# Transformer decoder layer: both ends rearranged, the preparation's key and value steps interleaved, the feed-forward remainder in chunks of 512 tokens

**Profile.** The page is one execution under the profiler, slowest core; times in us unless marked ns, Lnnn a source line. Parts: engine busy times, 40 slices in busy tenths (PEclk is TensorE's granted clock), DMA queues, the critical chain, the costliest instruction groups (busy, mean ns, idle before and its releaser), DMA issues.

```text
span 579.4 us, 6951 instructions
## 1 busy us (share of the span) xinstructions
PE 448.3 (77%) x2365; PEld 267.8 (46%) x2365; DVE 442.1 (76%) x912; ACT 325.7 (56%) x492; POOL 262.9 (45%) x224
## 2 busy tenths in 40 slices
PE   0777898999889898999798996999995904712770
PEld 0656354555445544655255653655543601212660
DVE  3987577997998799998855575756865594997693
ACT  5454466556656647555755445464454643985564
POOL 5400298887857886673232377542222210006720
PEclk9856899999999999999798998899999865965695
DMA  8905000000010000104557245542352301000013
GB/s 239 352 1 182 1 2 1 2 0 1 0 38 1 1 0 1 34 4 145 96 89 122 66 94 109 104 84 66 79 106 60 81 15 37 1 0 0 1 37 110
DMA packets 84200, 34.19 MB, mean 59 GB/s; under 512 B 72640, under 2 KB 81985, under 8 KB 84164
## 3 DMA queue, kind: packets, MB, share of 16 engines
q1 hardware_dynamic: 84164, 33.74, 24.3%
HBM read 13.81 MB, written 2.10 MB: 27 GB/s over the span
## 4 chain that ended last, share of the span: by engine, by line
PE 33%; DVE 32%; ACT 15%; issue 10%; POOL 7%; DMA 3%; ACTq 0%; DVEq 0%; POOLq 0%
PE ps L1278 32%; DVE reg L795 13%; DVE reg L1054 3%; POOL reg L497 3%; ACT reg L679 2%; POOL reg L457 2%; DMA reg<-reg 2%; POOL reg L396 2%; DVE stats L801 2%; ACT reg L525 1%; ACT xres L775 1%; DVE xres L795 1%; ACT xres L595 1%; DVE reg L1200 1%; DVE reg L1222 1%
## 5 line engine op out<-in xcount | busy, mean ns | idle before, releaser
L1278 PE MATMUL ps<-reg 128*128 128x512 f16 (+2 forms) x892 | 206.2, 391 | 23.4 <-ACT reg L630 6.6
L1278 PEld LDWEIGHTS ps<-reg 128*128 128x128 f16 (+2 forms) x892 | 115.5, 132 | 111.9 <-ACT reg L647 9.3
L485 POOL TENSOR_TENSOR reg<-reg 128x1601 f16<-128x1601 f32 x16 | 51.9, 3241 | 112.5 <-ACT reg L685 112.5
L1278 PE MATMUL ps<-vals,reg 128*128 128x257 f16 (+1 forms) x624 | 82.5, 288 | 6.1 <-ACT reg L679 6.1
L1278 PE MATMUL ps<-keysT,reg 128*128 128x512 f16 (+2 forms) x320 | 69.9, 337 | 9.3 <-DVE xres L795 6.9
L1278 PEld LDWEIGHTS ps<-vals,reg 128*128 128x128 f16 (+1 forms) x624 | 62.2, 103 | 24.7 <-issue 10.0
L679 ACT ACTIVATE reg<-ps,reg 128x512 f32<-128x512 f32 x64 | 32.8, 596 | 67.3 <-DVE reg L792 67.3
L426 POOL TENSOR_SCALAR reg<-reg 128x512 f32<-128x512 f32 x64 | 39.5, 617 | 65.4 <-ACT reg L630 59.8
L795 DVE SCALAR_TENSOR_TENSOR reg<-ps,ffc,reg 128x511 f32<-128x511 f32 (+2 forms) x56 | 45.2, 822 | 29.2 <-ACT reg L581 22.3
L795 DVE SCALAR_TENSOR_TENSOR reg<-ps,reg 128x512 f32<-128x512 f32 x64 | 43.2, 676 | 18.3 <-issue 9.6
L1278 PE MATMUL ps<-reg,w1q 128*128 128x512 f16 (+1 forms) x160 | 35.5, 364 | 25.4 <-DMA reg<-reg 21.2
(11 more groups left out here) (164 smaller groups left out, 679.8 us busy)
## 6 DMA issues: line engine op xcount, KB each, us to landing
xres<-in_x SPq DMA_DIRECT2D x4, 512.0 KB, 5.5
out<-xres SPq DMA_DIRECT2D x4, 512.0 KB, 2.9
reg<-in_xw SPq DMA_DIRECT2D x1, 1280.0 KB, 7.6
xres<-in_ctx SPq DMA_DIRECT2D x1, 1152.0 KB
reg<-in_xT SPq DMA_DIRECT2D x2, 514.0 KB, 8.7
reg<-in_xT SPq DMA_DIRECT2D x2, 513.0 KB, 4.0
reg<-in_WkT SPq DMA_DIRECT2D x1, 1024.0 KB, 7.7
reg<-in_WvT SPq DMA_DIRECT2D x1, 1024.0 KB, 9.9
```

The lines of the kernel that those rows point to most:

```text
L485: eng.tensor_tensor(p16[:, b, 1, 0:TK], p32[:, b], p16[:, b, 0, 0:TK], ALU.subtract).then_inc(S["p_lo"], 1)
L1278: return eng.matmul(out_, lhsT, rhs, start=start, stop=stop, skip_group_check=loose)
```

**Timings so far.**

| | value |
|---|---|
| median of 3 runs | 576.42 us |
| the profiled execution, its own time | 581.17 us |
| its span | 579.4 us |
| mean granted TensorE clock | 0.889 |
| PE busy | 448.3 us (77%) |
| DVE busy | 442.1 us (76%) |
| ACT busy | 325.7 us (56%) |
| POOL busy | 262.9 us (45%) |
| DVE busy, 20 to 60 us | 34.1 of 40 us |
| PE busy, 20 to 60 us | 29.1 of 40 us |
| DVE busy, 480 to 580 us | 74.3 of 100 us |
| ACT busy, 480 to 580 us | 63.6 of 100 us |
| PE busy, 480 to 580 us | 46.0 of 100 us |
| granted clock, 30 to 40 us and 520 to 540 us | 0.50 |

**Task.**

```python
def layer(x, ctx_768, ...):                      # x 1x2048x256, ctx 1x1601x192
    x = _layernorm(x + _L0_attn_ref(x, ...))     # RWKV attention, 16 heads of 64
    x = _layernorm(x + _L0_xattn_ref(x, ctx_768, ...))
    return _layernorm(x + _L0_ffn_ref(x, ...))

def _L0_xattn_ref(modality1, modality2, ...):
    x1, x2 = layernorm(modality1, ln1_g, ln1_b), layernorm(modality2, ln2_g, ln2_b)
    q, k, v = x1 @ Wq + bq, x2 @ Wk + bk, x2 @ Wv + bv
    attn = softmax(einsum('bqe,bke->bqk', q, k) * scaling)
    return einsum('bqk,bke->bqe', attn, v) @ Wo + bo

def act_quant(x):                                # per token
    scale = 127.0 / clip(max(abs(x), axis=-1, keepdims=True), 1e-05)
    return clip(round(x * scale), -128, 127) / scale

def _L0_ffn_ref(x, w1, conv_w, conv_b, w2):      # 256 -> 1024 -> 256
    h = bit_linear(x, w1)                        # act_quant(x) times ternary w1
    h = depthwise_conv1d(h, conv_w, conv_b)      # 3 taps along the tokens
    return bit_linear(silu(h), w2)
```

**Patch.** In the preparation, biases go to TensorE as broadcast views of a column and no longer through copies; the value-weight product has its own semaphore; the scaling of `WKT` by a row moves behind the product; ScalarE normalises five of the thirteen context tiles; the first four value tiles come ahead of the last key group; and the first units of the main loop wait for the last value tiles, the loop's start no longer. In the remainder, every tile is 512 wide; maxima start from the first tile's absolute value and rotate through four slots; the last token of a chunk, whose convolution needs the next chunk, is done apart; SiLU and maxima of chunk 0 start inside the attention loop; chunks 0 and 1 are scaled, rounded and multiplied among the convolutions of chunks 2 and 3. The second normalisation's last inverse root is now found on VectorE alone.

```diff
 DECAY_ROWS = (0, 64, 96)
...
...
+        def tail_bank(j, c):
+            return (c if j == 2 else CT + 1 + c) % 4
+        def last_column(j):
+            return h2[:, j // 2, :, (j % 2) * CH + CH - 1]
+        def tokens(j):
+            return CH - 1 if j < NCH - 1 else CH
+        def running_max(j):
+            return max0[:, 0:tokens(j)] if j == 0 else ps[:, 4, 0:tokens(j)]
+        def abs_slot(j, c):
+            return slots[:, ((CT - 1) * j + c - 1) % 4, 0:tokens(j)]
...
+            eng.wait_ge(S["ctx_scale"], 1)
+            context_rows(range(4 * DVE_GROUPS, KT))
+            for g in range(KG):
+                context_twice(g)
+            eng.wait_ge(S["keys_one"], 2)
+            keys_high(0)
+            keys_high(1)
+            weight_high(0)
             eng.wait_ge(S["m_read"], 1)
             eng.activation(qkw[:, 0], m232, ACT.Copy).then_inc(S["m_hi"], 1)
+            keys_high(2)
+            for m in range(4):
+                values_high(m)
+            keys_high(3)
+            for m in range(4, KT):
+                values_high(m)
...
+            def silu_rows(j, c):
+                h, m = hidden(c, j)[:, 0:tokens(j)], CT * j + c
+                if j < NCH // 2:
+                    eng.wait_ge(S["hidden_read"], m + 1)
+                else:
+                    eng.wait_ge(S["c_conv"], m - 2 * CT + 1)
+                eng.activation(h, h, ACT.Silu).then_inc(S["silu_out"], 1)
+                eng.wait_ge(S["silu_out"], m + 1)
+                if c:
+                    before = (CT - 1) * j + c - 4
+                    if before > 0:
+                        eng.wait_ge(S["max_out"], before)
+                    eng.activation(abs_slot(j, c), h, ACT.Abs).then_inc(S["abs_out"], 1)
+                else:
+                    if j == 1:
+                        eng.wait_ge(S["hidden_read"], 2 * CT)
+                        eng.wait_ge(S["edge_read"], 1)
+                    elif j:
+                        eng.wait_ge(S["max_out"], (CT - 1) * j)
+                    eng.activation(running_max(j), h, ACT.Abs).then_inc(S["abs_out"], 1)
...
                 for q in range(KCH, 2 * KCH):
                     bank_step((n, q))
...
-                silu_a(c)
+                if n >= NT - 1:
+                    for c in ((0, 1), (2, 3, 4), (5, 6, 7))[n - NT + 1]:
+                        silu_rows(0, c)
+            silu_last(0)
+            for c in range(5):
+                silu_rows(1, c)
+            middle(2, 0)
+            middle(2, 1)
             xq_high()
-            silu_a(2)
-            for c in range(CT):
-                middle_b(c)
-                if c < 5:
-                    silu_a(c + 3)
-                else:
-                    silu_b(c - 5)
-            silu_b(3)
-            silu_b(4)
-            silu_b(5)
+            silu_last(1)
+            middle(2, 2)
+            middle(2, 3)
             scales_out(0)
-            silu_b(6)
-            silu_b(7)
-            scales_out(1)
...
+            for c in range(5, CT):
+                silu_rows(1, c)
+            for c in range(4):
+                silu_rows(2, c)
+                middle(2, c + 4)
+                if c == 1:
+                    scales_out(1)
             round_hidden(0)
+            for c in range(4, CT):
+                silu_rows(2, c)
+                if c == CT - 1:
+                    silu_last(2)
+                middle(3, c - 4)
+            silu_rows(3, 0)
+            scales_out(2)
             round_hidden(1)
-            scales_out(2)
-            scales_out(3)
+            middle(3, 4)
+            silu_rows(3, 1)
+            middle(3, 5)
+            silu_rows(3, 2)
+            middle(3, 6)
+            silu_rows(3, 3)
+            middle(3, 7)
+            for c in range(4, CT):
+                silu_rows(3, c)
             eng.preload_act_table_set("natural_log_exp_and_others")
             round_hidden(2)
+            rows_out(0)
+            scales_out(3)
+            rows_out(1)
...
+            rows_out(3)
...
                 w = lnw[:, which]
-                eng.wait_ge(S[seed], 2 * count_ + 2)
+                if seed:
+                    eng.wait_ge(S[seed], 2 * count_ + 2)
+                else:
+                    eng.wait_ge(S["x2_var"], NCH)
+                    bits, guess = w[:, 0, 0:n].bitcast(I32), w[:, 1, 0:n].bitcast(I32)
+                    then(ts(guess, bits, -0.5, ALU.mult, 1597463007.0, ALU.add))
+                    for _ in range(2):
+                        then(eng.tensor_tensor(w[:, 2, 0:n], w[:, 1, 0:n], w[:, 1, 0:n], ALU.mult))
...
-            for k in range(2):
-                last = eng.tensor_tensor(WKT[:, k], WKT[:, k], row_g2, ALU.mult)
-            for k in range(2):
-                eng.tensor_copy(bc[:, 1, k], BVX[:, k:k + 1].to_broadcast([P, P]))
-                last = eng.tensor_copy(bc[:, 2, k], B2[:, k:k + 1].to_broadcast([P, P]))
...
-            for k in range(2):
-                last = eng.tensor_copy(bc[:, 0, k], KB[:, k:k + 1].to_broadcast([P, P]))
-            last.then_inc(S["kq_ready"], 1)
+            eng.tensor_tensor(QB, ps[:, 0, 2:4], BQ, ALU.add).then_inc(S["kq_ready"], 1)
...
             moments(0, [ctx32[:, k, 0:D2] for k in range(KT)], "ctx_var")
-            weight_low(0, 1)
-            eng.wait_ge(S["m2_ps"], 1)
+            eng.wait_ge(S["wvo_ps"], 1)
...
+            stt(lnw[:, 0, 2, 0:KT], mv[:, 0, 0:KT, 0], -1.0, lnw[:, 0, 3, 0:KT], ALU.mult, ALU.mult).then_inc(S["ctx_scale"], 1)
+            for k in range(4 * DVE_GROUPS):
                 normalise(ctx32[:, k, 0:D2], ctx32[:, k, 0:D2], 0, k).then_inc(S["ctx_normed"], 1)
...
+            stt(wvw[up, 1, 1], vb16[up], ident32[up, DB:DB + 1], vbias[up], ALU.mult, ALU.add).then_inc(S["vb_ready"], 1)
+            keys_low(2)
+            weight_low(1, 2)
+            for m in range(2):
+                values_low(m)
             eng.wait_ge(S["m_read"], 2)
             eng.wait_ge(S["m_hi"], 1)
             eng.tensor_tensor(qkw[:, 1], m232, qkw[:, 0], ALU.subtract).then_inc(S["m_hi"], 1)
             eng.wait_ge(S["m_hi"], 2)
+            for m in range(2, 4):
+                values_low(m)
+            keys_low(3)
+            for m in range(4, KT):
+                values_low(m)
+            weight_low(2, 0)
...
+            def largest_hidden(j, c):
+                eng.wait_ge(S["abs_out"], CT * j + c + 1)
+                if c > 1:
+                    eng.wait_ge(S["max_out"], (CT - 1) * j + c - 1)
+                dst = running_max(j) if c < CT - 1 else hmax[:, j * CH:j * CH + tokens(j)]
...
                     z_low(j + 2)
+                if n >= NT:
+                    for c in ((1, 2, 3), (4, 5, 6))[n - NT]:
+                        largest_hidden(0, c)
+                if n == NT + 1:
+                    bank_step((n, KCH))
+                    bank_step((n, KCH + 2))
...
-            def max_b(c):
-                eng.wait_ge(S["b_abs"], c + 1)
-                if c:
-                    eng.wait_ge(S["b_max"], c)
...
+            def conv(j, c):
+                h, y, m = ps[:, tail_bank(j, c)], hidden(c, j), CT * (j - 2) + c
+                eng.wait_ge(S["c_mid"], m + 1)
+                stt(y[:, 1:CH], h[:, 0:CH - 1], ffc[:, c, 0:1], y[:, 1:CH], ALU.mult, ALU.add)
+                if j == 2:
+                    eng.tensor_copy(edge[:, 2, c:c + 1], h[:, CH - 1:CH])
+                then(stt(y[:, 0:1], edge[:, j - 1, c:c + 1], ffc[:, c, 0:1], y[:, 0:1], ALU.mult, ALU.add))
+                stt(y[:, 0:CH - 1], h[:, 1:CH], ffc[:, c, 2:3], y[:, 0:CH - 1], ALU.mult, ALU.add).then_inc(S["c_conv"], 1)
...
-            eng.wait_ge(S["hmax_zero"], 1)
+            largest_hidden(0, CT - 1)
+            largest_last(0)
+            bank_step((NT + 1, 2 * KCH - 1))
             eng.wait_ge(S["xq_hi"], TPC * (NCH - 1) + 1)
             eng.tensor_tensor(by_tiles(xqh[:, 1]), xq32, by_tiles(xqh[:, 0]), ALU.subtract).then_inc(S["xq_lo"], 1)
-            max_a(0)
-            max_a(1)
-            max_a(2)
-            for c in range(CT):
-                conv_b(c)
-                if c + 3 < CT:
-                    max_a(c + 3)
-            max_b(0)
             token_scales(0)
-            max_b(1)
+            for c in range(1, CT):
+                largest_hidden(1, c)
+            largest_last(1)
+            conv(2, 0)
+            conv(2, 1)
             token_scales(1)
-            for c in range(2, 6):
-                max_b(c)
-            scale_hidden(0)
-            scale_hidden(1)
-            for c in range(6, CT):
-                max_b(c)
+            conv(2, 2)
+            conv(2, 3)
+            for c in range(4, CT):
+                conv(2, c)
+                largest_hidden(2, c - 3)
+            third_edge()
+            for c in range(3):
+                conv(3, c)
+                largest_hidden(2, c + 5)
+            largest_last(2)
+            conv(3, 3)
             token_scales(2)
+            onto_residual(0)
```

(180 more changed lines are left out.)

186 lines of the change are left out of this document (85 added, 101 removed).

**Predicted.** The prediction took the serial preparation (first 60 us) and the feed-forward tail (last 100 us) to lie whole on the path. Its sum was 576.4 - 6 - 16 = 554.4, say 555 us, between 545 and 568.

**After the run.** The edit cost 0.66% of the run time.

| kernel | median us | runs | ratio to the kernel before, 95% interval |
|---|---|---|---|
| before | 576.71 | 20 | |
| changed | 581.23 | 20 | 1.0066 [1.0034, 1.0097] |

By 2% this is no difference; it is clear of noise all the same, and slower. The profiled execution of the changed kernel has a span of 577.3 us at a mean granted clock of 0.906 (before: 579.4 at 0.889), because it was one of the quick ones of its kernel (579.14 us, of 579.11 to 584.65) and the profiled one of before a slow one (581.17).

A forecast was written before the change was run, and what follows sets the result against it.

The forecast's parts named there:

- 6 us saved in the preparation: Serial preparation, first 60 us: own semaphore for four matmuls, six copies dropped, values between key groups; 6 us saved.
- 16 us in the tail: Feed-forward tail, last 100 us: first two chunks scaled and multiplied under the last two's convolutions; 16 us saved.
- VectorE waits out 24 matmuls for a product that four of them make, and transposes come before all values: Preparation: VectorE waits 8.06 us for 24 matmuls, though four feed the value weights; transposes precede all value products, 10.12 us.
- The last convolution pass comes some 15 us later.: Tail: the last convolution pass, at 517.87 before, comes some 15 us later, behind other chunks' maxima and two residuals.
- where the forecast had 2: Tail convolutions on VectorE: sixteen wide passes become thirty-two half as wide, with about 2 us of extra small steps.
- I estimate 30 us behind it: Kernel's end: 30 us behind the last convolution pass instead of 61.5: four maxima, one chunk's scaling, conversion, product and normalisation.
- GpSimd's 14.76 us and a conversion: Tail's serial end: twelve GpSimd scalings, 14.76 us, and a 3.62 us conversion no longer stand alone before the residuals.
- The slower way that the prediction named: Tail: handing sixteen 512-column tiles between ScalarE, VectorE and TensorE costs 1.5 us each, 24 us, giving 579 us; slower: 0.03.

**Why the prediction was wrong: the work before the last convolution was undercounted, and the serial end stayed.**

The prediction said 555 us (545 to 568), from 6 us saved in the preparation and 16 us in the tail. Measured were 581.23 us, against 576.71 before.

**The preparation: right in kind, undersized.** The step was "VectorE waits out 24 matmuls for a product that four of them make, and transposes come before all values". With the preparation's edits alone the kernel took 567.55 us against 576.68, 9.1 us less, where 6 were forecast. The first key product started 12.3 us earlier (49.40 against 61.70); about 3 us of that are lost again on the way to the tail.

**The tail: wrong, and the cause of the outcome.** 581.23 - 567.55 = 13.7 us slower instead of 16 faster. The new tail does not do less VectorE work; it takes as many busy microseconds from the quantised rows to the end (75.4 us, with the old tail 74.7 us) and puts steps that others wait for behind steps that nobody waits for. The granted clock did not differ (0.72, with the old tail 0.70). Two steps of the forecast failed.

*"The last convolution pass comes some 15 us later."* It came 32.0 us later (537.7 against 505.7 with the old tail behind the same preparation). The 15 us were fairly counted: two residuals with their statistics about 7.5, three rounds of token scales 5.0, more maxima 2.0, three scalings 1.8, together 16.3 us by the trace. What was left out or undersized:

- The order of the start, +6.4 us. VectorE's wait for ScalarE's conversion of the quantised rows grew from 1.2 to 7.6 us. The edge step (chunk 2's first columns times their weight, for the last token of chunk 1), 0.16 us long, stood behind 11 us of normalisation and quantisation in VectorE's queue; ScalarE stood 11.4 us for it and then had to make up five SiLU tiles before it reached the conversion. TensorE stood 19.4 us, but the old tail has 19.1 us of this too. With three VectorE steps moved ahead of the normalisation, and nothing else, the kernel took 576.42 us: 4.8 us back. The Trainium skill, PSUM — Partial Sum Buffer, section Engine vs sequencer instructions, says that ScalarE's, VectorE's and GpSimd's queues are strictly first in, first out; by that rule the trace agrees: ScalarE's wait for this 0.16 us step was 11.4 us with the step behind the normalisation and 2.8 us with it ahead.
- The convolutions, +7.4 us where the forecast had 2. Eight half-wide ones of chunk 3 took 1.57 us each from start to next start, 12.6 us, and those of chunk 2 15.8 us together, where eight wide ones took 2.63 us each, 21.0 us. The 3.3 us between chunk 2 and chunk 3 are copies of edge columns and one-column steps beside GpSimd, up to 1.02 us instead of 0.21. Of the other 4.1 us about half lies in passes half as wide (0.66 us from start to next start, where half of a wide one is 0.60) and half in the second one-column step that each pair of narrow convolutions has. With these steps and the copies left out, the stretch from the quantised rows to the last convolution pass took 65.8 us and not 68.0: 2.2 us of their 7.3 busy microseconds, so a count by busy time overstates them.
- The end of the attention, +2.5 us. Three maxima and two convolutions were put ahead of the last attention tile's residual, which came at 459.0 and not at 454.2; half of that was made up later.

Other waits partly cancel: with the old tail VectorE stood 5.4 us before its first convolution, which is gone, and 3.8 us of new ones came. 2.8 us of these are at 524 us, where ScalarE converted all of chunk 1 (3.61 us) before the tile that VectorE needed. The first of the two residuals (517.1 to 521.3) lies just ahead of that wait, so it probably cost little of its own; this is argued from the trace, as no run moves that conversion.

*"I estimate 30 us behind it."* It was 39.6 us. The old tail has 61.5, so 22 us did go, where 31.5 were to go. The forecast had seen that GpSimd's 14.76 us and a conversion would be covered, and they are. But chunk 3's token scales stood in VectorE's queue behind the last normalisation of chunk 0, which waited 3.6 us for ScalarE, and its scaling behind that of chunk 1, 3.1 us of waiting and three small steps of 1.0 to 1.2 us. Moving the scales and the scaling ahead brought the rounding of chunk 3 forward by 6.6 us, measured from the last maximum, and gave nothing (583.34 us): the product then stood 9.14 us for the one pair of accumulator banks, still full with chunk 2. Only with those banks read first did time come back: with the start's order also mended, 576.32 to 572.49 us, and in the traces 36.8 to 32.1 us behind the last maximum. The change had folded the four pairs of banks for this product into one, and the forecast had not looked at them.

The slower way that the prediction named (1.5 us of hand-over on each of sixteen tiles, 579 us) came near the measured time by another road. In the dense stretch from 486 to 516 us VectorE was busy 29.2 of 30 us, so slots and banks did not hold it up; it was full there, and held up at the two ends.

The main cause of the loss, then, is the order of work in the in-order queues, together with the shared pair of banks: mending both brought 581.23 down to 572.49 us, 8.7 of the 13.7 us. That last time is from another chip, where the kernel before spread widely, and the interval of its ratio, 0.9869 [0.9765, 0.9974], contains the 0.9847 of the kernel with the old tail. So how much of the 13.7 us is left, and whether any is, stays open.

Order and banks are not the whole of the missed forecast, which put the tail 29.7 us lower than it came out (16 us gained, 13.7 us lost). With both mended, the last convolution pass still ends 29.1 us later than with the old tail (534.8 against 505.7), where 15 were forecast, and 35.1 us lie behind it, where 30 were. From the quantised rows to that pass VectorE waits 6.6 us, as much as with the old tail. What is left is its own work: the 16.3 us that were counted, the 7.4 us of the convolutions, and quantised rows that are ready 5.3 us later (472.5 against 467.2), 29.0 us in all. The stretch in which GpSimd and the first chunks' products are covered is real, but VectorE was not free under it. No run separates the price of the narrower passes, or of the work at the end of the attention.

**What to carry to other kernels.**

Before moving a serial end under an earlier stage, ask whether the engine that sets that stage has room: here VectorE was busy 29.2 of 30 us in the middle of it, so what was added ahead of the last maximum delayed it, unless it fell into a wait, as the first residual probably did. In in-order queues place first whatever another engine waits for, however small, and check after each move what waits next, an accumulator bank as well as an engine. A change that touches both ends of a kernel is best measured end by end: 9.1 us gained at one hid behind 13.7 us lost at the other.

**What the runs showed of the hardware that was not expected.**

One-column VectorE steps on SBUF operands take 0.21 us alone, but 0.95, 0.94 and 1.02 us while GpSimd runs its 1.23 us scalings. VectorE in order of time, changed kernel:

```profile
487.62 0.21 DVE L866 SCALAR_TENSOR_TENSOR reg<-edge,ffc,reg 128x1 f32<-128x1 f32 x1
487.87 1.41 DVE L866 SCALAR_TENSOR_TENSOR reg<-ps,ffc,reg 128x511 f32<-128x511 f32 x2
489.19 0.15 DVE L1294 COPY edge<-ps 128x1 f32<-128x1 f32 x1
489.25 0.95 DVE L866 SCALAR_TENSOR_TENSOR reg<-edge,ffc,reg 128x1 f32<-128x1 f32 x1
490.24 0.75 DVE L866 SCALAR_TENSOR_TENSOR reg<-ps,ffc,reg 128x511 f32<-128x511 f32 x1
```

The Trainium skill, SBUF — State Buffer, section SBUF: two separate sides, says that VectorE and GpSimd share a port pair as an exclusive lock for a whole instruction, for VectorE steps in a two-port mode or, against a GpSimd instruction that reads SBUF, with two SBUF inputs. The trace agrees: the 511-wide passes with one input from the accumulator kept their 0.74 us beside GpSimd, and the steps with both inputs in SBUF stretched until a scaling ended. GpSimd's scalings follow each other every 1.23 us from 482.79 and again from 495.15, so one ends near 482.79 + 6 x 1.23 = 490.17, and the stretched step ends at 490.20. The other four stretched edge steps (0.94, 1.02 and twice 0.44 us) also end within 0.06 us of such an end. The one at 487.62 took 0.21 us although GpSimd was busy; a scaling ended near 487.71, within it.

A small VectorE step right behind a wide one costs less than its listed time: from one convolution to the next it was 2.16 us with the 0.21 us step and 2.03 us without it, so 0.13 us.
